# Filler products of TensorE ahead of x's transposes in a decoder layer on eight cores: thirteen whole ones in place of short, whole and interleaved ones

## Chip, cores and metric

The kernel runs on one Trainium2 chip, on all 8 cores. Each core takes one half (128 tokens) of one of four sequences. The time is the device time of the slowest core in microseconds, from one launch. TensorE's clock has two levels in the records, 1.2 and 2.4 GHz. The profile writes the granted clock as a share of the upper one.

## What is computed

One decoder layer with a normalisation ahead of each of three parts, cut to what matters:

```python
x = x + attn(layernorm(x), Wq, Wk, Wv, Wo, lambdas, gn_w, gn_b)   # differential attention, 16 heads, 4 KV heads, RoPE
x = x + routed(layernorm(x), token_ids, ctx, ctx, ctx)            # one of 4 blocks a token, by its id
x = x + moe(layernorm(x), router_w, gate_w, up_w, down_w, ...)    # 8 experts, top 2, and a shared one
# attn:
#   q, k, v = x @ Wq, x @ Wk, x @ Wv; rope on both halves of q and k
#   a1, a2 = softmax(q1 k1^T * s + mask), softmax(q2 k2^T * s + mask)
#   out = (a1 - lam * a2) v; group norm per head; out @ Wo
```

x is 4 x 256 x 256. The filler products compute nothing of this. They multiply a tile of ones into a bank of PSUM that is overwritten later.

## The kernel before

Each core computes keys, values and queries for all 256 tokens of its sequence (two blocks of 128, `NT` = 2), and everything after attention for its own 128. The order on every engine is written out by hand: one program for each of SyncE, GpSimd, ScalarE, VectorE and TensorE, tied by semaphores. Nothing is scheduled by a planner.

**The start.** SyncE issues the two halves of `x_in` first (L318), then constants and weights; ScalarE issues the weights of the keys and of the first queries (L511). While x travels, VectorE fills `filler`, a bf16 tile of ones (L720, L721), and TensorE multiplies it by itself: four short products of 128 columns (L1094), then seven whole ones of 512 (`warm(7, 7)`, L1096, recorded at L1085). They wait for nothing but the two memsets (`f_ready`).

**x.** For each block VectorE takes the statistics of a token (L735, L737) and subtracts the mean (L739, `a_xc`). TensorE transposes the block in two products (`transposed`, recorded at L1089) into a bank of PSUM and runs one whole filler behind them (`warm(7, 1)`). ScalarE copies the first transposed block to `xt` (L515), VectorE the second (L745). The scale 1/std is not applied to x. GpSimd computes it (L360, L362) and multiplies it into the tables of cosine and sine (L368).

**Projections and rotation.** TensorE computes keys and the first queries of both blocks (`projection`, L1107), then the others once their weights are there. VectorE multiplies the results by the tables (`rotate`, L772 and L777), for which it waits for TensorE's projection (`a_proj`) and for GpSimd's tables (`a_table`).

**GpSimd's own list.** Behind the tables GpSimd clears `kt` (L377), computes `gn` and `centre`, the masks of the routed part (`routes`, L392 to L401), and adds the halves of the rotated later queries (L408). Then comes `shift(0, 0)` (L416, L418): it takes VectorE's row maxima of the first scores and writes them into `stack_q`, split in two. TensorE's next transposes of queries (L1124) wait for it, and all four groups of attention follow from there. Later in the program, further fillers (`warm(WARM_BANK, n)`) stand between the group norm and the routed part. They are not touched.

Semaphore `f_ready` counts VectorE's memsets: 1 and 2 for the two pieces of `filler`, 3 for `ones`, which `summed` waits for.

Of the kernel before, what the change touches and what calls it, by code (L numbers as in the profile page):

```python
# [27 lines left out]
P = 128  # L28
# [38 lines left out]
def build(nc, a, out):  # L67
    ctx = ExitStack()
    with ctx:
        def sb(name, shape, dt=F32):  # L70
            return ctx.enter_context(nc.sbuf_tensor(name, shape, dt))

        def sem(name):
            return ctx.enter_context(nc.semaphore(name))
# [23 lines left out]
        filler = sb("filler", [P, 4 * P], BF16)  # L98
# [48 lines left out]
        with ExitStack() as attention:  # L147
# [25 lines left out]
        bank = ctx.enter_context(nc.psum_tensor("bank", [P, 8, 512], F32))  # L173
# [7 lines left out]
        f_ready, i_zero, i_ready, blk_ready, z_ready, c_ready = (  # L181
            sem(n) for n in ("f_ready", "i_zero", "i_ready", "blk_ready", "z_ready", "c_ready"))
# [10 lines left out]
        a_sum, a_pv, a_pv_read, a_inv = (  # L193
            sem("a_" + n) for n in ("sum", "pv", "pv_read", "inv"))
# [49 lines left out]
        def ring_use(g, i):  # L244
            if g == 0 and i in FIRST_USES:
                return FIRST_USES[i]
            return 4 + 10 * min(g, 2) + 8 * max(g - 2, 0) + i
# [7 lines left out]
        def taken(k):  # L255

            if k in QUERIES_DVE:
                return a_qt1, QUERIES_DVE.index(k) + 1
            return a_taken, k + 1 - sum(q < k for q in QUERIES_DVE)
# [35 lines left out]
        def at(j):  # L295

            return sum(n for _, n in HGROUPS[:j])
# [405 lines left out]
        def _(dve):  # L703
            steps, turn = [0], [0]

            def mark(ins):
                ins.then_inc(dve_done, 1)
                steps[0] += 1
# [8 lines left out]
                dve.tensor_copy(passed[:, k:k + 1], one_col)  # L717

            one_col = filler[:, 0:1]
            dve.memset(filler[:, 0:P], 1.0).then_inc(f_ready, 1)  # L720
            dve.memset(filler[:, P:], 1.0).then_inc(f_ready, 1)  # L721
            mark(dve.memset(one[:, :], 1.0))
            dve.memset(ones[:, :], 1.0).then_inc(f_ready, 1)
            mark(dve.memset(blk[:, :], 0.0))
# [356 lines left out]
        def _(pe):  # L1081
            def warm(b, n):

                for _ in range(n):
                    pe.matmul(bank[:, b, :], filler[:, 0:P], filler[:, :], start=True, stop=True)  # L1085

            def transposed(o, src, n):
                for c in range(n):
                    last = pe.transpose(o[:, c * P:(c + 1) * P], src[:, c * P:(c + 1) * P], ident[:, :])  # L1089
                return last  # L1090

            pe.wait_ge(f_ready, 1)
            for _ in range(4):
                pe.matmul(bank[:, 7, 0:P], filler[:, 0:P], filler[:, 0:P], start=True, stop=True)  # L1094
            pe.wait_ge(f_ready, 2)
            warm(7, 7)  # L1096

            pe.wait_ge(i_ready, 1)
            for t in range(NT):
                pe.wait_ge(a_xc, t + 1)  # L1100
                transposed(bank[:, XT_BANK[t], :], x_in[:, t, :], ND).then_inc(a_xt_mm, 1)
                warm(7, 1)

            def projection(t, o, w, cs=range(ND)):
                pe.wait_ge((a_xt0, a_xt1)[t], 1)
# [76 lines left out]
            def summed(g, s):  # L1182

                if g < NG - 1 or s == 0:
                    pe.wait_ge(a_kept, 2 * NT * g + NT * (s + 1))
                pe.wait_ge(*taken(ring_use(g, (S_01, S_11)[s] + 1)))
                if s == 0:
                    pe.wait_ge(*(f_ready, 3) if g == 0 else (a_inv, g))
                for h in range(REP):
                    dst = bank[VW * h:VW * (h + 1), SUM_BANK, :]  # L1190
                    if s == 0:
                        last = pe.matmul(dst, ones[:, :], probs_0[:, g % 2, h, :, :].rearrange("p l t -> p (l t)"),  # L1192
                                         start=True, stop=False, skip_group_check=True)
                    else:
                        last = pe.matmul(dst.rearrange("p (l t) -> p l t", l=2)[:, :, P:], ones[:, :],  # L1195
                                         probs_1[:, g % 2, h, :, :], start=False, stop=True, skip_group_check=True)
                if s == 1:
                    last.then_inc(a_sum, 1)
# [9 lines left out]
            def outputs(g):  # L1208
                for part in (summed, valued):
                    for s in range(NT):  # L1210
                        part(g, s)
# [52 lines left out]
            for g in range(NG - 1):  # L1264
# [25 lines left out]
                if g + 2 < NG:  # L1290
                    for t in range(NT):
                        queries(g + 2, t)
            shifted(NG - 1, 0)
            summed(NG - 2, 0)
            for l in range(2):
                scores_t(NG - 1, 0, l)
            shifted(NG - 1, 1)
            summed(NG - 2, 1)
            valued(NG - 2, 0)
            for l in range(2):  # L1300
# [235 lines left out]
```

## Time and profile before

| | us |
|---|---|
| three runs | 101.7, 99.5, 91.96 |
| median | 99.5 |
| the profiled execution | 91.93 |
| its span on the slowest core (core 1) | 90.2 |
| spans of the eight cores | 88.0 to 90.2 |
| TensorE busy on core 1 | 82.3 (91%) |
| VectorE, GpSimd, ScalarE busy | 64.8, 60.3, 48.4 |

The profiled execution's own time stands beside its span: 1.7 us lie before the first and behind the last instruction. All rows further down are of that execution. Times in them are from the span's start of the core named.

### The profile page before, as it was taken

The numbers are of one execution on the slowest core, as the hardware profiler recorded it, in microseconds if no ns is written. First come the engines' busy times: TensorE is split into PE (matmuls) and PEld (weight loads), VectorE is DVE, ScalarE is ACT, GpSimd is POOL, SyncE is SP. The second block draws the span as 40 slices with busy tenths as digits, with TensorE's granted clock in tenths as the row PEclk, the third lists the DMA queues.
The fourth block names the chain that finished last, engine by engine and source line by source line (L and its number), as shares of the span: only waits on it lengthen the run. The fifth ranks groups of instructions, "written<-read, shape, count | busy, mean of one in ns | idle before, by whom it ended". The sixth has DMA issues, their size and how long they took to land.

```text
span 90.2 us, 1754 instructions; the slowest of 8 cores (88.0 to 90.2 us)
## 1 busy us (share of the span) xinstructions
PE 82.3 (91%) x602; PEld 60.2 (67%) x602; DVE 64.8 (72%) x171; ACT 48.4 (54%) x99; POOL 60.3 (67%) x99
## 2 busy tenths in 40 slices
PE   5926997998999999999989999999999999999970
PEld 2216947766859567855654476749875989999950
DVE  5167299999796769958987699888644579856510
ACT  5010037997597849594964944741493644563300
POOL 5407989960189999899399734356997799980000
PEclk9996699999999999999999999999999999999999
DMA  0969999999899500000000000000000000000001
GB/s 5 228 178 286 316 282 345 330 330 345 271 348 278 167 0 7 0 0 0 4 0 0 7 0 0 0 0 7 0 0 0 0 0 4 0 7 0 0 0 58
DMA packets 5537, 8.58 MB, mean 95 GB/s; under 512 B 564, under 2 KB 4629, under 8 KB 5528
## 3 DMA queue, kind: packets, MB, share of 16 engines
q1 hardware_dynamic: 5240, 8.16, 29.9%
q10 hardware_dynamic: 288, 0.30, 1.0%
q8 instruction: 5, 0.08, 0.3%
q14 instruction: 4, 0.03, 0.1%
HBM read 8.33 MB, written 0.13 MB: 94 GB/s over the span
## 4 chain that ended last, share of the span: by engine, by line
PE 77%; DVE 9%; DMA 6%; issue 2%; POOL 2%; ACT 1%; SPq 0%; DVEq 0%
PE bank L1124 7%; PE bank L1166 6%; DMA x_in<-dram_x 6%; PE bank L1380 6%; PE bank L1151 5%; PE bank L1381 5%; PE bank L1107 4%; PE bank L1330 4%; PE bank L1148 4%; PE bank L1339 4%; PE bank L1192 3%; PE bank L1085 3%; PE bank L1175 3%; PE bank L1386 3%; PE bank L1320 2%; PE bank L1195 2%
## 5 line engine op out<-in xcount | busy, mean ns | idle before, releaser
L568 ACT ACTIVATE probs<-bank 128x512 f32<-128x512 f32 x24 | 13.2, 598 | 6.3 <-PE bank L1166 6.0
L815 DVE TENSOR_REDUCE nmax<-bank 128x2 f32<-128x512 f32 (+1 forms) x24 | 15.3, 681 | 1.2 <-PE bank L1151 1.1
L302 POOL TENSOR_TENSOR gu_lo<-gu,gu_hi 128x704 fp32r<-128x704 f32 x8 | 13.3, 1687 | 0.5 <-DVE y L943 0.5
L1151 PE MATMUL bank<-kt,qt 128*128 128x256 f32 (+1 forms) x32 | 11.5, 426 | 0.0
L1166 PE MATMUL bank<-qt,kt 128*128 128x512 f32 x24 | 9.5, 440 | 0.3 <-ACT qt L557 0.2
L1124 PEld LDWEIGHTS bank<-ident_r,stack_q 128*128 128x128 f32 x64 | 8.5, 190 | 1.3 <-issue 0.5
L1124 PE MATMUL bank<-ident_r,stack_q 128*128 128x128 f32 x64 | 8.9, 274 | 0.0
L444 POOL TENSOR_SCALAR_AFFINE_SELECT probs<-probs 128x512 f32<-128x512 f32 x14 | 8.6, 635 | 0.0
L1148 PE MATMUL bank<-mask,ident_b 128*128 128x256 bf16 (+1 forms) x24 | 7.6, 317 | 0.0
L1085 PE MATMUL bank<-filler 128*128 128x512 bf16 x20 | 7.2, 460 | 0.0
L1107 PE MATMUL bank<-wqkv,xt 128*128 128x128 f32 (+1 forms) x32 | 6.9, 377 | 0.0
L674 ACT ACTIVATE gate_t<-bank,half_b 128x176 f32<-128x176 f32 (+1 forms) x9 | 3.7, 424 | 5.5 <-PE bank L1386 4.5
L302 POOL TENSOR_TENSOR dn_lo<-dn,dn_hi 128x1024 fp32r<-128x1024 f32 (+1 forms) x3 | 6.6, 2219 | 0.0
L1151 PEld LDWEIGHTS bank<-kt,qt 128*128 128x128 f32 x32 | 6.3, 196 | 0.2
L574 ACT ACTIVATE gu_hi<-gu 128x704 fp32r<-128x704 f32 x8 | 6.2, 786 | 0.0
L1107 PEld LDWEIGHTS bank<-wqkv,xt 128*128 128x128 f32 x32 | 5.5, 243 | 0.7
L557 ACT ACTIVATE qt<-bank 128x512 fp32r<-128x512 f32 x8 | 4.8, 600 | 2.1 <-PE bank L1124 2.1
L1166 PEld LDWEIGHTS bank<-qt,kt 128*128 128x128 f32 x24 | 4.2, 190 | 2.4 <-ACT qt L557 1.2
L416 POOL TENSOR_SCALAR stack_q<-nmax 128x8 fp32r<-128x8 f32 x8 | 1.9, 238 | 5.5 <-DVE nmax L815 5.4
L1380 PE MATMUL bank<-gu_hi,xnt 128*128 128x352 f32 x16 | 5.5, 346 | 0.0
L1386 PE MATMUL bank<-gu_hi,xnt 128*128 128x352 f32 x16 | 5.2, 324 | 0.0
L1381 PE MATMUL bank<-gu_lo,xnt 128*128 128x352 f32 x16 | 5.2, 322 | 0.0
(198 smaller groups left out, 203.6 us busy)
## 6 DMA issues: line engine op xcount, KB each, us to landing
gu<-dram_gu SPq DMA_DIRECT2D x4, 704.0 KB, 12.8
dn<-dram_dn SPq DMA_DIRECT2D x1, 1664.0 KB, 19.0
ct<-dram_ctx SPq DMA_DIRECT2D x1, 1024.0 KB, 10.6
sgu<-dram_sgu SPq DMA_DIRECT2D x1, 712.0 KB, 9.4
wo<-dram_wo SPq DMA_DIRECT2D x1, 512.0 KB, 7.8
wqkv<-dram_wqkv SPq DMA_DIRECT2D x1, 384.0 KB, 6.3
x_in<-dram_x SPq DMA_DIRECT2D x2, 128.0 KB, 4.5
wqkv<-dram_wqkv ACTq DMA_DIRECT2D x1, 256.0 KB, 5.1
```

The costliest lines, as they stand in the source:

```text
L302: return engine.tensor_tensor(lo, w, hi.bitcast(F32), ALU.subtract)
L444: pool.affine_select(block, block, [[0, REP], [1, P]], ALU.is_ge, 0.0, base=0, channel_multiplier=-1).then_inc(a_kept, 1)
L568: act.activation(prob(g, s, t, l), ring_bank(k).rearrange("p (h s) -> p h s", h=REP), ACT.Exp, scale=DH ** -0.5).then_inc(a_taken, 1)
L815: dve.tensor_reduce(out, score_bank(g, i).rearrange("p (m s) -> p m s", m=n), AX_X, ALU.max, negate=True).then_inc(a_max, 1)
L1085: pe.matmul(bank[:, b, :], filler[:, 0:P], filler[:, :], start=True, stop=True)
L1107: last = pe.matmul(o, xt[:, c, t * P:(t + 1) * P], w[:, c, :], start=c == 0, stop=c == ND - 1)
L1124: last = pe.matmul(ring_bank(k)[:, h * P:(h + 1) * P], stack_q[:, t, REP * g + h, :, :, :].rearrange("p l v d -> p (l v d)"), ident_r[:, : ...
L1148: pe.matmul(diagonal, ident_b[:, :], mask[:, :].unsqueeze(1).to_broadcast([P, 2 * len(heads), P]), start=True, stop=False, skip_group_chec ...
L1151: last = pe.matmul(o[:, j, :, :], qt[:, REP * g + h, t * P:(t + 1) * P], kt[:, :, g, 0:n], start=False, stop=True, skip_group_check=True)
L1166: pe.matmul(o, kt[:, l, g, s * P:(s + 1) * P], qt[:, REP * g:REP * (g + 1), t * P:(t + 1) * P], start=not masked, stop=True, skip_group_ch ...
L1380: pe.matmul(o, lhs, rhs[0], start=start, stop=False, skip_group_check=True)
L1381: pe.matmul(o, lhs, rhs[1], start=False, stop=False, skip_group_check=True)
```

## The change

TensorE now runs thirteen whole fillers in a row as soon as `filler` is written, ahead of the transposes. The four short ones, and the one whole filler behind each pair of transposes, are gone. `filler` is written by one memset, so `f_ready` counts one less and the wait for `ones` is for 2.

```diff
@@ block.vector
-            dve.memset(filler[:, 0:P], 1.0).then_inc(f_ready, 1)
-            dve.memset(filler[:, P:], 1.0).then_inc(f_ready, 1)
+            dve.memset(filler[:, :], 1.0).then_inc(f_ready, 1)
...
@@ block.tensor
             pe.wait_ge(f_ready, 1)
-            for _ in range(4):
-                pe.matmul(bank[:, 7, 0:P], filler[:, 0:P], filler[:, 0:P], start=True, stop=True)
-            pe.wait_ge(f_ready, 2)
-            warm(7, 7)
+            warm(7, 13)

             pe.wait_ge(i_ready, 1)
             for t in range(NT):
                 pe.wait_ge(a_xc, t + 1)
                 transposed(bank[:, XT_BANK[t], :], x_in[:, t, :], ND).then_inc(a_xt_mm, 1)
-                warm(7, 1)
...
-                    pe.wait_ge(*(f_ready, 3) if g == 0 else (a_inv, g))
+                    pe.wait_ge(*(f_ready, 2) if g == 0 else (a_inv, g))
```

TensorE's list from its start to the transposes of the keys, before (L1094 and L1085 are fillers, L1089 the transposes of x, L1107 the projections, L1114 the keys):

```order
L1094 MATMUL bank<-filler 128x128 x4
L1085 MATMUL bank<-filler 128x512 x7
L1089 MATMUL bank<-ident,x_in 128x128 x2
L1085 MATMUL bank<-filler 128x512
L1089 MATMUL bank<-ident,x_in 128x128 x2
L1085 MATMUL bank<-filler 128x512
L1107 MATMUL bank<-wqkv,xt 128x128 x8
L1107 MATMUL bank<-wqkv,xt 128x384 x3
L1114 MATMUL bank<-ident_r,stack_k 128x128 x8
```

And the same place after the change, where the lines are L1084 for the fillers, L1088 for the transposes of x, and L1102 and L1109 for what follows:

```order
L1079 UNCONDITIONAL_BRANCH
L1084 MATMUL bank<-filler 128x512 x13
L1088 MATMUL bank<-ident,x_in 128x128 x4
L1102 MATMUL bank<-wqkv,xt 128x128 x8
L1102 MATMUL bank<-wqkv,xt 128x384 x3
L1109 MATMUL bank<-ident_r,stack_k 128x128 x8
```

All fillers stand ahead of the transposes now, and the projections follow the four transposes at once. From there on the list is the same.

VectorE's list at its start, the difference (`filler` is the tile of ones, `ones` that of the sums of attention):

```order
 L702 UNCONDITIONAL_BRANCH
-L720 MEMSET filler 128x128
-L721 MEMSET filler 128x384
-L722 MEMSET one 1x128
-L723 MEMSET ones 128x32
+L720 MEMSET filler 128x512
+L721 MEMSET one 1x128
+L722 MEMSET ones 128x32
```

The two pieces have become one, and nothing else moved. The lists of ScalarE, GpSimd and SyncE are the same.

## Rows read from the trace of the kernel before

**Rows 1.** Span and mean granted clock of each core.

```profile
core 0: 89.9 us, clock 0.981
core 1: 90.2 us, clock 0.981
core 2: 89.8 us, clock 1.000
core 3: 90.0 us, clock 0.978
core 4: 89.9 us, clock 0.981
core 5: 88.0 us, clock 1.000
core 6: 89.3 us, clock 1.000
core 7: 88.2 us, clock 0.998
```

**Rows 2.** The page of core 1: granted clock in tenths, in 40 slices of 2.26 us.

```profile
PEclk9996699999999999999999999999999999999999
```

**Rows 3.** Timeline of TensorE on core 1: start, length, line, count [idle before <- releaser].

```profile
1.52 2.83 PE L1085 MATMUL bank<-filler 128*128 128x512 bf16 x7
5.87 0.41 PE L1089 MATMUL bank<-ident,x_in 128*128 128x128 f32 x2 [1.52 <-DVE x_in L739]
6.11 0.38 PE L1085 MATMUL bank<-filler 128*128 128x512 bf16 x1
7.45 0.69 PE L1089 MATMUL bank<-ident,x_in 128*128 128x128 f32 x2 [0.96 <-DVE x_in L739]
```

**Rows 4.** The same of core 6.

```profile
1.52 3.18 PE L1085 MATMUL bank<-filler 128*128 128x512 bf16 x7
...
7.58 0.63 PE L1085 MATMUL bank<-filler 128*128 128x512 bf16 x1
```

**Rows 5.** Chain of work of core 5, later fillers: start, us, what.

```profile
52.75 0.86 PE bank L1085 x4
```

**Rows 6.** Stretch of core 1: us, busy of PE, PEld, DVE, ACT, POOL, clock, DMA.

```profile
7.30:10.60 3.30, 3.15 (x14) 2.99 (x15) 1.45 (x7) 0.20 (x1) 3.14 (x6) 0.50 1.02 289
```

**Rows 7.** Timelines of VectorE and GpSimd, first core 5, then core 1.

```profile
5.61 0.28 POOL L360 TENSOR_TENSOR var_a<-mv_a,const 128x2 f32<-128x2 f32 x1 [2.27 <-DVE mv_a L737]
...
8.12 0.42 DVE L772 TENSOR_TENSOR rope<-bank,table 128x256 f32<-128x256 f32 x1 [0.94 <-POOL table L368]
...
17.39 0.25 POOL L416 TENSOR_SCALAR stack_q<-nmax 128x8 fp32r<-128x8 f32 x1
...
7.16 0.28 POOL L360 TENSOR_TENSOR var_a<-mv_a,const 128x2 f32<-128x2 f32 x1 [3.83 <-DVE mv_a L737]
...
11.01 0.42 DVE L772 TENSOR_TENSOR rope<-bank,table 128x256 f32<-128x256 f32 x1 [1.72 <-PE bank L1107]
...
19.78 0.25 POOL L416 TENSOR_SCALAR stack_q<-nmax 128x8 fp32r<-128x8 f32 x1
```

**Rows 8.** Timeline of GpSimd on core 0.

```profile
17.77 0.25 POOL L416 TENSOR_SCALAR stack_q<-nmax 128x8 fp32r<-128x8 f32 x1
```

**Rows 9.** Stretches of core 0 (two rows), then of core 1.

```profile
17.10:20.40 3.30, 2.33 (x14) 1.49 (x12) 2.69 (x6) 3.00 (x5) 1.24 (x3) 1.00 1.00 343
20.50:23.80 3.30, 3.30 (x15) 3.03 (x14) 2.11 (x4) 1.08 (x2) 0.45 (x2) 0.50 0.98 303
...
17.10:20.40 3.30, 3.27 (x23) 2.33 (x21) 3.30 (x7) 3.17 (x5) 2.43 (x4) 1.00 0.99 328
```

**Rows 10.** Instructions on the tile filler, core 1: ns min/median/max, first and last start.

```profile
L720 DVE MEMSET filler<- x1: 165/165/165, 0.9 to 0.9; 128x128 bf16 x1
L721 DVE MEMSET filler<- x1: 378/378/378, 1.1 to 1.1; 128x384 bf16 x1
```

**Rows 11.** Timeline of TensorE on core 5.

```profile
5.89 0.44 PE L1089 MATMUL bank<-ident,x_in 128*128 128x128 f32 x2 [0.23 <-DVE x_in L739]
```

## The prediction

> **What bounds the kernel now.** I read the spans of the cores first, since the time is that of the slowest [rows 1]. Core 1 ends last at 90.2 us, and the fastest, core 5, at 88.0. The profiled execution took 91.93 us, so 1.7 lie around the span. The page's clock row of core 1 [rows 2] shows two slices at 0.6 in the first 15 us, and full clock elsewhere. So the second thing to read is TensorE by core up to 14 us.
>
> On core 1 the seven whole fillers take 2.83 us, and 3.18 on core 6 [rows 3, 4]. Whole fillers at the low level (1.2 GHz) last 0.63 each in the records and start 0.425 apart ((3.18 - 0.63) / 6). At the high level (2.4 GHz) one lasts 0.38 [rows 3], and four in a row take 0.86, 0.215 apart [rows 5]. Core 1 therefore rose to the high level at about 3.9 us. Core 6 had not risen at 7.58, where its last filler still takes 0.63. The granted clock of such early stretches reads 1.00 before the first change, so there I go by durations. The fillers of core 1 end at 4.35. TensorE then idles 1.52 us for the first half of x, runs two transposes and one filler, idles 0.96 for the second half [rows 3], and from 7.3 to 10.6 it is granted 0.50 [rows 6]. The second transposes and the projections fall into that stretch.
>
> The third view is the handover to VectorE and GpSimd. On core 5 the first rotation of the keys (L772) waits 0.94 us for GpSimd's table, on core 1 it waits 1.72 for TensorE's projections [rows 7]. The two tracks meet at L416, GpSimd's first shift of the queries. From GpSimd's first step on x (L360) to L416 it is 17.39 - 5.61 = 11.78 us on core 5, where GpSimd alone sets the pace, and 19.78 - 7.16 = 12.62 on core 1 [rows 7]. So the late, cold projections cost core 1 only 0.84. GpSimd's own chain covers the rest.
>
> The fourth view is what follows L416. From there to the end it is 90.22 - 19.78 = 70.4 on core 1, 88.0 - 17.4 = 70.6 on core 5, but 89.9 - 17.8 = 72.1 on core 0 [rows 1, 7, 8]. Core 0 is granted 0.50 from 20.5 to 23.8, after a stretch (17.1 to 20.4) in which TensorE was busy 2.33 of 3.30 us. Core 1 was busy 3.27 of the same stretch and kept its clock [rows 9]. Such a fall costs 1.6 us (72.1 - 70.5).
>
> **The change part by part.** (a) One memset of 512 columns in place of 128 and 384. These took 165 and 378 ns [rows 10], which is 0.83 ns a column more, so 0.48 us for 512. The fillers start near 1.4 instead of 1.1. VectorE has nothing else to do before x comes, so its own part costs nothing. The semaphore count (2 for 3) goes with it, at nothing.
>
> (b) Thirteen whole fillers, 6656 columns, for four short and nine whole, 5120. All cold they take 13 x 0.425 = 5.5 us and end at 6.95. With core 1's rise at 3.9, 5.9 are done cold and 7.1 follow at 0.215, so they end at 5.4. All of it lies ahead of `i_ready`, long given. Queued behind them on TensorE are the transposes. On core 1 the second half of x is centred at 7.4, so its transposes wait for nothing new. On core 5, whose clock was up by its second transposes at 5.89 (0.44 for two) [rows 11], the fillers end near 5.9 for a rise at 4.8, so the second transposes come 0.1 to 0.3 late. At worst (all cold, 6.95) they come 1.2 to 1.4 late. VectorE's wait of 0.94 covers the first part of that. Behind it there is more slack: L772 came 1.34 later after L360 on core 1 than on core 5 (11.01 - 7.16 against 8.12 - 5.61), and L416 only 0.84 later [rows 7], so 0.5 was absorbed. The cost on an early core lies between 0 and 0.3 (1.4 + 0.3 for a late rise, less 0.94 and 0.5), and I take 0, since such a core ends last only after a fall.
>
> (c) No filler between and behind the transposes. That frees two slots of 0.2 to 0.4 us on TensorE ahead of the projections. It is worth nothing where VectorE waits for the table, and up to 0.4 where it waits for TensorE. It is inside (d).
>
> (d) What the longer row buys is a clock that is up before the projections on every core. Before, the fillers end at 4.35 (core 1) or 4.70 (core 6), and core 1 gets its first half of x at 5.87. After, they end between 5.4 and 6.95, so TensorE is busy from 1.4 until x is there or nearly. Then core 1 goes by GpSimd's track: 0.84 less, 89.4. The nearest rows for the size of this are 11.78 and 12.62 [rows 7]. The bounds are 0 (the clock falls all the same) and 0.84.
>
> (e) What it gives back is the cover of the gap after 17 us. On the cores whose projections came late (1, 2, 4, 6), TensorE works through that gap, as core 1 does [rows 9]. On the early ones (0, 3, 5, 7) it idles there. Two of these four fell, cores 0 and 3: their spans are 1.7 to 2.0 over those of 5 and 7, and their mean clocks 0.981 and 0.978 [rows 1]. None of the late ones fell there (the 0.981 of cores 1 and 4 is the fall of [rows 6] and its like). After the change all eight are early. I put the chance that a core falls at 0.4, between the 2 in 8 of all and the 2 in 4 of the early ones.
>
> The sum for core 1: 90.2 - 0.84 = 89.4, or with a fall 91.0. Core 4 (89.9 before) ends at 89.1, or 90.7 with a fall. Core 6 (89.3) ends at 89.0, since its projections were less late and I estimate 0.3 of gain there, or at 90.6. Cores 0 and 3 stay at 89.9 and 90.0 with their falls and would be 88.3 without. The slowest of eight is then 91.0 with chance 0.4, 90.6 or 90.7 with 0.6 x (1 - 0.6 x 0.6) = 0.38, and 89.4 to 90.3 otherwise (core 2 falling, or an early core). The mean is 0.4 x 91.0 + 0.38 x 90.7 + 0.22 x 89.9 = 90.6. With the 1.7 around it this is 92.3, 0.4 over the profiled 91.93. That is no change that can be told: a measurement of this kernel tells about 2%, 1.8 us.
>
> The median of the three runs shown is 99.5 and they lie from 91.96 to 101.7. Two of them are 8 to 11% above the profiled one, and nothing in its trace tells why. Nothing in the change reaches it. I forecast the execution like the profiled one, and let the range reach to those.
>
> One rule of the Trainium skill speaks against (c). "TensorE: Matmul & The Clock Gate", Part 4, says that transposes through TensorE do not count as busy for the clock gate as matmuls do. By that rule, removing the fillers beside the transposes would let the clock of a core with late x fall again. The trace cannot separate this: core 1's clock fell with fillers there, but after two idle waits [rows 3, 6]. By the rule (d) would be worth 0 on core 1 and the time 91.9; by the rows it is 0.84. It is the third rival.
>
> **The rivals.** *The gain stands.* No core that gets x late falls at 20 us, and the slowest span is 89.4 (core 1) to 90.0 (an early core that fell): 91.1 to 91.7 us. For it: six of eight cores did not fall before. Against it: the gap after 17 us is on all cores now.
>
> *The latest core falls.* This ends on the slower side. Its place is the gap between the last first-group scores and L416, its price 1.6 us on the core with the latest x, and it decides as soon as that core's low stretch begins at 20 to 22 us: 91.0 + 1.7 = 92.7, slower by 0.8 (1%). A second fall of the same core, or fillers that delay its transposes, would add up to 0.8: 93.5. For it: two of four early cores. Against: it must hit one particular core.
>
> *The change does not do what it says.* Between the end of the fillers and late x there is still an idle stretch (5.4 to 7.4 on core 1 but for two transposes), so the clock falls there as it did. Then the projections come late as now, the gap after 17 us stays covered, and the time is 91.9. For it: rows 3 and 6. Against: the first idle stretch shrinks from 1.52 to about 0.4 us.
>
> **How the numbers follow.** Gains and falls balance to within 0.6 us of 92.3 (the slowest core is a middle one, or an early one that fell): 0.4. The gain stands: 0.2. The latest core falls: 0.25. The change does not steady the clock: 0.15. The forecast's own range is 91.1 to 93.3. The low end of the full range takes in a slowest core with earlier x (0.5 us less than here): 90.6. The high end reaches to runs like the other two shown: 101. None of the cases alone passes 2% either way. What is left for that is x arriving earlier or later than here by a us, and the spread of the runs: 0.08 faster, 0.08 slower, 0.84 the same.
>
> **What would show it.** Right: 13 fillers from about 1.4, ending between 5.4 and 6.95, with the later ones at 0.215 apart; no core granted 0.50 between 7 and 11; L360 to L416 11.6 to 11.9 us on all cores, those with late x too; VectorE's wait before L772 ending on GpSimd's table; TensorE idle after 17 us on all; and one to four cores with a low stretch starting at 19 to 22, each with 72 from L416 to the end against 70.5. Wrong: (d) if the core with the latest x still shows 12.6; (e) if no core falls at 20 us or if the slowest one has no fall; (b) if L772 on the slowest core waits for TensorE. If a core's clock falls at another place, the sum has missed a term.

## The result and the profile after

| | before | after |
|---|---|---|
| runs, us | 101.7, 99.5, 91.96, 92.19, 101.64 | 100.61, 100.99, 99.99, 100.82, 101.43 |
| median | 99.5 | 100.82 |
| the profiled execution | 91.93 | 100.61 |
| its slowest span | 90.2 (core 1) | 98.9 (core 5) |

The comparison leaves out runs that it holds for disturbed, and so sets runs of after near 100 against the two of before near 92. It gives 1.093, with a 95% interval from 1.075 to 1.112: slower by 9%. With all five runs on either side the loss is smaller: the medians are 1.3 us apart and the means 3.4 (97.4 and 100.8). Three of the five runs of before lie near 100 as well. Further runs of before show that it has the same event as after, only less often.

The cores of the changed kernel, one by one, answer to [rows 1]:

```profile
core 0: 97.2 us, clock 0.837
core 1: 98.7 us, clock 0.836
core 2: 97.7 us, clock 0.833
core 3: 97.1 us, clock 0.835
core 4: 98.2 us, clock 0.836
core 5: 98.9 us, clock 0.825
core 6: 98.2 us, clock 0.836
core 7: 98.1 us, clock 0.836
```

Before, the lowest mean clock of a core was 0.978. Here they are all at 0.82 to 0.84. The clock row of the page (core 5, 40 slices) shows where:

```profile
PEclk9999975788888888888888888888888888888888
```

Up to 12 us the row reads full, where [rows 2] had its two slices at 0.6. From there on it is 0.8 to the end, but for the slices around 16 us, and no row of before shows that level. The stretches of core 0 give the level (us, busy of PE, PEld, DVE, ACT, POOL, clock, DMA share, GB/s):

```profile
7.20:11.20 4.00, 3.96 (x22) 2.85 (x22) 3.21 (x12) 0.93 (x3) 3.84 (x8) 1.00 0.99 308
...
12.60:16.00 3.40, 3.40 (x22) 2.76 (x21) 2.91 (x6) 3.15 (x5) 3.16 (x6) 0.81 1.04 329
...
20.00:40.00 20.00, 19.95 (x142) 14.72 (x146) 15.15 (x27) 13.70 (x26) 14.94 (x29) 0.81 0.50 160
40.00:60.00 20.00, 20.00 (x192) 11.18 (x185) 15.23 (x36) 11.69 (x26) 11.25 (x18) 0.81 0.00 1
```

0.81 is neither of the two levels (1.2 and 2.4 GHz) but a third. All eight cores reach it between 11.4 and 12.6 us and keep it to the end, but for a stretch of core 5 at 0.50 (14.7 to 18.1), which ends at 0.81 again.

The clock of the front stage went as forecast, its gain did not come. TensorE, VectorE and GpSimd of core 1 (start, us, what):

```profile
1.51 5.73 PE L1084 MATMUL bank<-filler 128*128 128x512 bf16 x13 [1.51 <-DVE filler L720]
7.03 0.78 PE L1088 MATMUL bank<-ident,x_in 128*128 128x128 f32 x4
8.16 3.96 PE L1102 MATMUL bank<-wqkv,xt 128*128 128x128 f32 x22 [0.35 <-ACT xt L515]
...
9.77 0.42 DVE L771 TENSOR_TENSOR rope<-bank,table 128x256 f32<-128x256 f32 x1 [0.65 <-PE bank L1102]
...
6.43 0.28 POOL L360 TENSOR_TENSOR var_a<-mv_a,const 128x2 f32<-128x2 f32 x1 [3.10 <-DVE mv_a L736]
...
19.30 0.25 POOL L416 TENSOR_SCALAR stack_q<-nmax 128x8 fp32r<-128x8 f32 x1
```

Thirteen fillers stand in one row against [rows 3]. The projections ahead of the keys' transposes are eleven instructions, and the trace has two records for each, hence x22. They took 3.96 us at the full level, where [rows 6] had 14 products in 3.3 us at 0.50. VectorE still waits for the projections, 0.65 us against 1.72 [rows 7]. From L360 to L416 it is 19.30 - 6.43 = 12.87 us, where it was 12.62, since part of it runs at 0.81 now.

The price is read from L416 to the end of the span. On core 1 it is 98.7 - 19.3 = 79.4 us, and it was 70.4 [rows 1, 7]: 9.0 more. Over the cores 79.3 to 80.0 stand against the 70.5 of those of before that kept their clock there, so 8.8 is the usual price. That is the whole of the loss against the runs near 92: 92 + 9 = 101.

### The profile page after: what moved, and what is told of

It is laid out like the page before. It is cut to its first block, busy times and chain, and to the rows that moved or that the text cites. A ratio compares the mean times of both kernels' runs of the same rounds, so it can differ in the third digit from the quotient of the medians.

```text
span 98.9 us, 1753 instructions; the slowest of 8 cores (97.1 to 98.9 us)
## 1 busy us (share of the span) xinstructions
PE 92.7 (94%) x602; PEld 67.9 (69%) x602; DVE 65.0 (66%) x170; ACT 48.8 (49%) x99; POOL 60.0 (61%) x99
## 4 chain that ended last, share of the span: by engine, by line
PE 87%; DVE 5%; DMA 4%; issue 2%; DVEq 0%
PE bank L1119 8%; PE bank L1161 8%; PE bank L1146 7%; PE bank L1375 6%; PE bank L1376 5%; PE bank L1143 5%; PE bank L1187 5%; PE bank L1325 5%; PE bank L1334 4%; PE bank L1170 4%; PE bank L1102 4%; DMA x_in<-dram_x 4%; PE bank L1084 3%; PE bank L1381 3%; PE bank L1173 2%; PE bank L1190 2%
## 5 line engine op out<-in xcount | busy, mean ns | idle before, releaser
L1146 PE MATMUL bank<-kt,qt 128*128 128x256 f32 (+1 forms) x32 | 13.8, 504 | 0.0
L1119 PEld LDWEIGHTS bank<-ident_r,stack_q 128*128 128x128 f32 x64 | 10.1, 222 | 1.0 <-issue 0.4
L1161 PE MATMUL bank<-qt,kt 128*128 128x512 f32 x24 | 10.4, 480 | 0.1
L1119 PE MATMUL bank<-ident_r,stack_q 128*128 128x128 f32 x64 | 9.9, 296 | 0.0
L1084 PE MATMUL bank<-filler 128*128 128x512 bf16 x24 | 8.3, 476 | 1.5 <-DVE filler L720 1.5
L1143 PE MATMUL bank<-mask,ident_b 128*128 128x256 bf16 (+1 forms) x24 | 9.1, 379 | 0.0
L1146 PEld LDWEIGHTS bank<-kt,qt 128*128 128x128 f32 x32 | 7.9, 246 | 0.9 <-issue 0.5
L416 POOL TENSOR_SCALAR stack_q<-nmax 128x8 fp32r<-128x8 f32 x8 | 1.9, 239 | 7.9 <-DVE nmax L814 7.7
L1102 PE MATMUL bank<-wqkv,xt 128*128 128x128 f32 (+1 forms) x32 | 6.6, 358 | 0.0
L1084 PEld LDWEIGHTS bank<-filler 128*128 128x128 bf16 x24 | 2.9, 127 | 4.6 <-issue 2.5
L1375 PE MATMUL bank<-gu_hi,xnt 128*128 128x352 f32 x16 | 6.0, 377 | 0.0
L1014 DVE SCALAR_TENSOR_TENSOR gate_a<-gate_t,bank 128x176 f32<-128x176 f32 (+1 forms) x9 | 3.1, 356 | 4.0 <-ACT gate_t L674 4.0
## 6 DMA issues: line engine op xcount, KB each, us to landing
gu<-dram_gu SPq DMA_DIRECT2D x4, 704.0 KB, 12.6
```

What stands on the lines that cost most here:

```text
L1102: last = pe.matmul(o, xt[:, c, t * P:(t + 1) * P], w[:, c, :], start=c == 0, stop=c == ND - 1)
L1119: last = pe.matmul(ring_bank(k)[:, h * P:(h + 1) * P], stack_q[:, t, REP * g + h, :, :, :].rearrange("p l v d -> p (l v d)"), ident_r[:, : ...
L1143: pe.matmul(diagonal, ident_b[:, :], mask[:, :].unsqueeze(1).to_broadcast([P, 2 * len(heads), P]), start=True, stop=False, skip_group_chec ...
L1146: last = pe.matmul(o[:, j, :, :], qt[:, REP * g + h, t * P:(t + 1) * P], kt[:, :, g, 0:n], start=False, stop=True, skip_group_check=True)
L1161: pe.matmul(o, kt[:, l, g, s * P:(s + 1) * P], qt[:, REP * g:REP * (g + 1), t * P:(t + 1) * P], start=not masked, stop=True, skip_group_ch ...
L1375: pe.matmul(o, lhs, rhs[0], start=start, stop=False, skip_group_check=True)
```

## The experiments

Every run lists the mean clock of each core. In all of them neighbouring cores (0 and 1, 2 and 3, 4 and 5, 6 and 7) fell together or not at all. So I count **low pairs**, four chances in each run: both cores have a mean clock under 0.92, mostly 0.82 to 0.85, where all others are at 0.96 or more. A run with no low pair takes 91 to 94 us in most kernels, one with any takes 99 to 102. The kernels went to four chips, four kernels at a time, with runs of the kernel before on each chip:

| chip | kernel | runs | median us | low pairs |
|---|---|---|---|---|
| 1 | before | 11 | 100.53 | 14 of 44 |
| 1 | before, again | 6 | 100.48 | 6 of 24 |
| 1 | 13 fillers of zeros | 7 | 100.70 | 20 of 28 |
| 1 | 13, and those between kept | 8 | 100.61 | 23 of 32 |
| 1 | row of before, none between | 6 | 91.87 | 1 of 24 |
| 2 | before | 11 | 100.24 | 11 of 44 |
| 2 | no fillers | 6 | 91.74 | 0 of 24 |
| 2 | 9 fillers | 6 | 100.37 | 12 of 24 |
| 2 | 20 fillers | 6 | 93.36 | 1 of 24 |
| 2 | 13, other queries late | 6 | 95.39 | 0 of 24 |
| 3 | before | 23 | 92.14 | 1 of 92 |
| 3 | 16 fillers | 12 | 91.90 | 0 of 48 |
| 3 | 13, projections wait for the table | 6 | 101.06 | 9 of 24 |
| 3 | 13, x times zero | 12 | 91.91 | 0 of 48 |
| 3 | 13, all held back | 6 | 102.03 | 4 of 24 |
| 4 | before | 29 | 92.27 | 7 of 116 |
| 4 | changed kernel again | 8 | 100.67 | 13 of 32 |
| 4 | 13, x times zero | 12 | 91.47 | 0 of 48 |
| 4 | 16 fillers | 14 | 92.54 | 3 of 56 |
| 4 | no fillers | 12 | 91.73 | 0 of 48 |

In its first five runs the changed kernel had 18 low pairs of 20. On which chip is not recorded.

### Is it the kernel or the run? (chip 1)

**The kernel before, unchanged:**

> The kernel before, unchanged, for the clocks of every core in five timed runs. The changed kernel had the granted clock at 0.81 of full from about 12 us to the end on all cores of the profiled run, and its five runs took 99.99 to 101.43 us. Kernel before: 91.96, 92.19, 99.5, 101.64, 101.7. Theory A (all cores of a die at full clock in the projections bring on the 0.81 level): some runs near 92 with all cores at 0.98 to 1.00, some near 100 with one die or both near 0.83. Theory B (chance, the change has no part in it): the same mixture, and the share of groups of cores that fall is like that of the changed kernel, 8 or 9 of 10 dies.

Five of six runs had a low pair, all near 100.5; the sixth took 92.32. So the median of 99.5 shown ahead of the prediction is the ordinary time of the kernel before on such a chip, and the profiled 91.93 the rarer one. The kernel before has the fall too, on the first two chips in a quarter to a third of its pairs.

**The fillers' data:**

```diff
-            dve.memset(filler[:, :], 1.0).then_inc(f_ready, 1)
+            dve.memset(filler[:, :], 0.0).then_inc(f_ready, 1)
```

> The changed kernel with filler full of zeros in place of ones. The fillers keep TensorE busy but toggle nothing in its data. Theory A (what counts is that every core comes to the projections and the first scores at full clock at the same time): no difference, mean clock 0.83 on most cores, 99 to 101.5 us. Theory C (the products of the fillers themselves are the load that brings the level down): the cores stay at 0.98 to 1.00 and most runs take 90 to 92.5 us.

20 of 28 low, every run at 100.0 to 101.5. Ones or zeros in the fillers make no difference to be seen.

**The fillers between the transposes, put back:**

```diff
+                warm(7, 1)
```

> Thirteen whole fillers ahead, but the one filler behind each pair of transposes kept, fifteen in all. Theory D (taking the fillers between away is what does it): like the kernel before, runs near 92 among them. Theories A and C: like the changed kernel, 99 to 102 us in all or nearly all runs.

23 of 32 low. Their removal is not the cause.

**Only that removal** (the four short and seven whole ones ahead stay as before):

```diff
-                warm(7, 1)
```

> The kernel before (four short and seven whole fillers) without the fillers behind the transposes. Theory D: like the changed kernel, 99 to 102 us in all runs, clock 0.83. Theory A: more cores fall to the low level between 7 and 11 us or rise late, so more runs near 92 than before; projections later by up to a us on a core.

One of 24 low, median 91.87, against 14 of 44 for the kernel before beside it. The two parts of the change work against each other: the removal alone makes falls rare, the longer row makes them the rule. On core 1 of this kernel the clock was at 0.50 from 7.3 to 10.7 us, and most of the projections ran in that stretch:

```profile
7.20 5.52 PE L1106 MATMUL bank<-wqkv,xt 128*128 128x128 f32 x22
```

### Length of the row and place of the projections (chip 2)

**No fillers, nine, twenty,** each with none between (the edit for nine; the others put 20 there, or leave the line and its wait out):

```diff
-            warm(7, 13)
+            warm(7, 9)
```

> The changed kernel without any filler ahead of the transposes (those later in the program stay). Pairs of neighbouring cores (0-1, 2-3, 4-5, 6-7) fall to 0.82 together: 18 of 20 pairs in the changed kernel, 20 of 72 in the kernel before, 1 of 24 without the fillers between. Theory A (a pair falls when both its cores run the projections at full clock): TensorE starts cold with x and is low through the projections on all cores, so 0 of 24 pairs fall and all runs take 90.5 to 93 us. Theory F (a low clock early only puts the fall off; it comes once both cores are high and busy, anywhere): 10 or more of 24 pairs fall, later than 12.5 us, runs of 97 to 101 us.

> Nine whole fillers ahead in place of thirteen, none between. Theory A: they end near 5.3 at the low clock, up to 1.5 us ahead of x, so between the changed kernel (90% of pairs) and the one with 4 short and 7 whole and none between (4%): 20 to 60% of pairs fall. Theory G (the count of filler products decides): 9 whole are the 9 whole of before, so 28% or fewer.

> Twenty whole fillers ahead. They end at 7.0 to 8.4 us, the clock is high on all cores at the projections, which come up to 1.5 us later. Theory A: 80% or more of the pairs fall, at 12.5 to 14 us, and runs take 100 to 102.5 us.

Without fillers no run had a low pair. The ratio to the runs of before without one is 0.999 (0.989 to 1.009), and the median is 91.74 where the kernel before had 100.24. Nine gave 12 of 24. Its cores show both kinds side by side:

```profile
core 0: 96.8 us, clock 0.835
core 1: 97.4 us, clock 0.834
core 2: 88.1 us, clock 1.000
core 3: 89.9 us, clock 0.997
core 4: 89.5 us, clock 0.997
core 5: 88.3 us, clock 0.999
core 6: 97.4 us, clock 0.835
core 7: 98.4 us, clock 0.824
die 0 (median of its cores): 93.3 us, clock 0.916
```

The projections of its cores 0, 1 and 3:

```profile
6.26 4.09 PE L1102 MATMUL bank<-wqkv,xt 128*128 128x128 f32 x22
...
6.83 3.96 PE L1102 MATMUL bank<-wqkv,xt 128*128 128x128 f32 x22
...
7.52 5.45 PE L1102 MATMUL bank<-wqkv,xt 128*128 128x128 f32 x22
```

In the pairs that fell both cores had projected at the full level. In pairs 2-3 and 4-5 one core had not (5.45 and 5.51 us), and they stayed up. Twenty was expected to fall as thirteen does, or more, and fell once in 24. In the profiled execution all cores projected at the full level, but later, core 1 as follows:

```profile
9.01 3.96 PE L1102 MATMUL bank<-wqkv,xt 128*128 128x128 f32 x22 [0.35 <-ACT xt L515]
```

That contradicts "full clock at the projections" as the whole condition. Its ratio is 1.016 (1.004 to 1.028), which fits the delay of the longer row.

**The other queries' projections behind the keys' transposes:**

```diff
-            pe.wait_ge(s_wq, 16)
-            projection(0, bank[:, QB_BANK[0], 0:QB], w_qb).then_inc(a_proj, 1)
-            projection(1, bank[:, QB_BANK[1], 0:QB], w_qb, range(ND - 1))
             pe.wait_ge(c_ready, 2)
             keys(0)
             keys(1)
+            pe.wait_ge(s_wq, 16)
+            projection(0, bank[:, QB_BANK[0], 0:QB], w_qb).then_inc(a_proj, 1)
+            projection(1, bank[:, QB_BANK[1], 0:QB], w_qb, range(ND - 1))
```

> The changed kernel with the projections of the later queries (two products of 384 columns and one half, fp32) moved behind the transposes of the keys. The clock is high as in the changed kernel, but the stretch from 7 to 11 us is less dense. Theory A1 (it is the dense fp32 stretch at 7 to 11 us at full clock on both cores of a pair that brings the fall): fewer pairs fall, under 50%. Theory A2 (it is full clock as such in the first 12 us): 80 to 100% fall as in the changed kernel. Where none falls the order costs 0 to 1.5 us.

None of 24, with thirteen fillers. It isn't free: TensorE idles where those products stood, and core 1 is at 0.50 for 6.8 us (us, busy as above, clock):

```profile
11.50:18.30 6.80, 6.58 (x19) 4.49 (x19) 2.07 (x7) 1.51 (x4) 4.29 (x7) 0.50 1.00 311
```

The ratio is 1.038 (1.032 to 1.045). It fits that the unbroken stretch of projections matters, but the falls to 0.50 changed with it, so it does not show that. Nor did the changed kernel itself run on this chip.

### Timing, data, and a chip that seldom falls (chips 3 and 4)

**Sixteen; a wait ahead of the projections; all engines held back.** One line carries each: sixteen for thirteen; with thirteen, TensorE's first projection waits for GpSimd's second table; with thirteen, every engine waits for three large memsets of VectorE at the start.

```diff
-            warm(7, 13)
+            warm(7, 16)
...
+            pe.wait_ge(a_table, 2)
...
+            dve.wait_ge(go, 3)
```

> Sixteen whole fillers ahead. Measured so far, pairs of cores that fall to 0.82: 9 fillers 12 of 24, 13 fillers 18 of 20, 20 fillers 1 of 24, though with 20 every core is at full clock through the projections. With 16 the projections start about 0.7 us later than with 13. Theory T (a pair falls when both cores run the projections at full clock within the first 11 to 12 us): between 13 and 20, some 40 to 80% of pairs. Theory A as first stated (full clock at the projections, whenever): over 80%.

> Thirteen fillers as in the changed kernel, but TensorE waits for GpSimd's second table (8.4 to 9.2 us) before the projections. They then stand at about 8.6 to 12.5 us, as with 20 fillers, without the seven further fillers. Theory T (the time or the place beside the other engines decides): 0 to 20% of pairs fall; runs 93 to 95 us, since the projections come 1.3 us late. Theory H (it is the seven more fillers at full clock that keep the load steady and so save the pair): 80% or more fall, runs of 100 to 103 us.

> The changed kernel with a start held back on every engine until VectorE has cleared three tiles (about 5 us), so everything, transfers too, moves later together. Theory T1 (time since the start of the program decides; the projections at 12 to 16 us come too late to bring the fall): under 20% of pairs fall, 96 to 98 us in the undisturbed runs. Theory T2 (what runs beside the projections decides, as transfers and GpSimd's and VectorE's work): 80% or more of pairs fall, 105 to 107 us.

On this chip the kernel before had one low pair in 92, so the 0 of 48 of sixteen says nothing alone. The other two do, since each keeps thirteen fillers. They had 9 and 4 of 24 beside that 1 of 92. So neither a pause ahead of the projections nor a start some 5 us later removes the fall. By number, 4 of 24 lies under the 20% that was expected if the time since the start decides. That bound was set for a chip on which the kernel falls often, so it settles nothing here.

The profiled executions of both had no low pair, but the mean clocks of the others tell when they fell. In the changed kernel's trace core 1 has 0.836 over 98.7 us, so 98.7 x 0.164 = 16.2 us of clock are missing, and it fell at 12.4. With the start held back, a low core has 0.845 over 104.2, and 104.2 x 0.155 is 16.2 too. So it was low for as long, and fell 5.5 us later, near 18. That is an estimate, and it gives 17.4 to 18.6 for seven of the eight low cores. The projections ended at 16.9 to 17.9 in the profiled execution of this kernel, against 10.8 to 12.1 in that of the changed one: the fall moved with the program.

**x times zero:**

```diff
-                dve.tensor_scalar(x_in[:, t, :], x_in[:, t, :], mv_a[:, t, 0:1], None, ALU.subtract)
+                dve.tensor_scalar(x_in[:, t, :], x_in[:, t, :], 0.0, None, ALU.mult)
```

> The changed kernel with x multiplied by zero where its mean is taken off, so that attention works on zeros (queries, keys, values and scores are zero; the later parts work on x itself). Same instructions at the same times. Theory E (the fall answers to what the products toggle, an electric load): 0 to 20% of pairs fall, runs near 91.5 us. Theory K (it answers to busy time of TensorE alone, whatever the data): 80% or more of pairs fall, 100 to 101 us.

None of 48, again on the chip that seldom falls. This and sixteen needed the changed kernel beside them, so all went to a fourth chip together:

> The changed kernel unaltered, as the control of the three beside it on one chip: in the last batch the kernel before had 1 low pair of neighbouring cores in 92, against 11 to 14 in 44 in the two batches ahead of it, so the chips differ and the kernels of that batch had no row of thirteen beside them. If the fall is what the row of thirteen brings on any chip: over half of the pairs low, median 99.5 to 101.5. If it needs a chip like the first two: on a chip where the kernel before has under 1 in 20 low, this one has few too and lies at 91 to 93.

> Thirteen fillers, x replaced by zero times x, so the same instructions at the same places run on zeros from the projections on; the fillers keep their data. If the fall comes from the power that x's products draw: no pair low, 91 to 93, while the unaltered row of thirteen beside it has over half low. If it comes from the order and timing of instructions alone: as many low pairs as the control, 99.5 to 101.5.

> Sixteen fillers instead of thirteen; all else as changed. Twenty had 1 low pair in 24, nine had 12 in 24. If the fall needs the start of the projections at full clock before about 9 us: fewer low pairs than the control, between the two, with a median of 92 to 100.5. If the length of the row doesn't matter: as many as the control.

> No fillers ahead of the transposes and none between. It had no low pair in 24. If the early rise of the clock is the cause, none to 2 in 48 here, median 91.3 to 92.5, 7 to 9 us below the kernel before wherever that one has low pairs in most runs. If the last batch's chip explains its result: as many as the kernel before.

The changed kernel again: 13 low pairs of 32, all eight runs above 100, while 23 of the 29 runs of the kernel before had none (7 pairs of 116). So the effect belongs to the kernel, and how often either kernel falls differs from chip to chip. With the same instructions on a zero x: 0 of 48. Sixteen: 3 of 56, like the kernel before. No fillers: 0 of 48, ratio 0.9985 (0.995 to 1.002).

The execution of the changed kernel profiled here has pairs 0-1 and 2-3 up, the others down:

```profile
core 0: 89.9 us, clock 0.979
core 1: 88.6 us, clock 1.000
core 2: 90.7 us, clock 0.978
core 3: 88.3 us, clock 0.997
core 4: 98.5 us, clock 0.836
core 5: 98.3 us, clock 0.836
core 6: 97.4 us, clock 0.837
core 7: 98.1 us, clock 0.836
```

The scores of cores 1 and then 4 (ns min/median/max):

```profile
L1161 PE MATMUL bank<-qt,kt x24: 390/398/585, 20.1 to 48.4; 128*128 128x512 f32 x24
...
L1161 PE MATMUL bank<-qt,kt x24: 431/435/662, 21.3 to 53.4; 128*128 128x512 f32 x24
```

And the same stretch on cores 0 and 4:

```profile
20.00:40.00 20.00, 19.70 (x162) 13.98 (x165) 16.49 (x30) 14.82 (x28) 15.17 (x29) 1.00 0.53 169
...
20.00:40.00 20.00, 19.93 (x141) 14.82 (x140) 15.61 (x28) 13.38 (x25) 13.92 (x25) 0.81 0.54 168
```

TensorE is as busy at either level and completes 162 products or 141.

### What the profiled executions show together

I read the 22 projections and the falls in all 18 profiled executions (before, after and the sixteen kernels). Counted by pairs, with random x, a start not held back and the other queries not moved:

| projections of the pair | pairs | fell |
|---|---|---|
| one core or both at the low level for some of them (4.7 us or more) | 25 | 0 |
| both full (up to 4.4 us), both begun by 8.3 us | 20 | 15 |
| both full, one begun at 8.5 us or later (sixteen, twenty) | 11 | 0 |

In all 15 the first core's fall came 0.1 to 0.8 us after the later core of the pair had finished its projections, and the other core's stands 0.2 behind it (each core's times are from its own start). With nine fillers that was at 11.2 at the earliest, with thirteen at up to 12.9, with the start held back near 18 by the estimate above: the fall goes with the projections, not with a time of the launch. This is a count over kernels and partly over chips, not an experiment of its own.

It leaves out what the profiled executions don't show. Those of the kernel before, of none between, of the wait for the table, of sixteen and of twenty have no low pair, though other runs of these kernels have. So the two noughts say that these pairs stayed up, not that such pairs can't fall. What bears the first line is nine, with both kinds in one execution, and the kernel without fillers, with no low pair in any of its 18 runs. The third line rests on sixteen and twenty alone, four of its pairs on the chip that seldom falls. The four pairs with the start held back were all full, begun at 12.6 to 13.9, and none fell in that execution. The eight pairs profiled on zero x were all full and begun by 8.1 us, and none fell.

Two low pairs don't fit the place behind the projections. Both are of the kernel before. In a run on the first chip (100.55 us) cores 6 and 7 have 0.913 and 0.912 over 92.6 and 93.4 us, so about 8 us of clock are missing. In one on the fourth (100.06 us) cores 4 and 5 have 0.877 and 0.876, and about 12 are missing. Against the 16.2 us of a pair that falls at 12 us, that puts their falls near 50 and 33 us, an estimate. In both runs the other pair of the same die was low for longer (0.818 to 0.836). No trace shows such a fall.

The Trainium skill, "TensorE: Matmul & The Clock Gate", Part 1 ("Seeing it yourself"), tells of a peak-current limiter that takes a whole die of four cores to 13/16 of 2.4 GHz once a third core on it runs dense matmuls, and that depends on the data. 13/16 is 0.8125, and the level here is 0.81; zero x brought no fall in 96 pairs, 48 of them beside 13 low pairs of 32 with the real x: in both the runs agree. In the unit they don't. Die 0 of the kernel with nine fillers had cores 0 and 1 at 0.83 and cores 2 and 3 at 1.00. Nor is dense work on all cores enough: the first profiled execution without fillers has all eight cores at 0.997 to 1.000 over spans of 88.1 to 89.8 us, and TensorE is busy for 19.7 to 19.9 of the 20 us from 20 to 40 on each of them, on core 0 as follows:

```profile
20.00:40.00 20.00, 19.69 (x162) 14.27 (x166) 16.38 (x29) 15.07 (x29) 15.28 (x29) 1.00 0.50 163
```

## Why the prediction was wrong

The step that failed is a sentence on the two longer runs shown: "nothing in its trace tells why. Nothing in the change reaches it." I took them for a state of the chip and forecast an execution like the profiled one. The change reaches them. It raised the low pairs from a quarter or a third (the kernel before on the first two chips) to 18 of 20 in its first five runs, on the fourth chip from 7 of 116 to 13 of 32, and one low pair sets the time. The spread of 10 us in the times of before was the largest term in sight, and the sum left it out. Of its size something could have been said: two of three runs had it. The prediction's own last sign, a fall at another place that the sum has missed, is what came: at 11.4 to 12.6 us on all eight cores.

The other steps:

- (a) The fillers start at 1.51, not near 1.4. Cost nothing.
- (b) They end between 5.9 and 7.2 us (5.4 to 6.95 forecast). On core 1 the clock rose only at 7.4, so its row is all cold, and such a row ends at 1.51 + 5.73 = 7.24: the forecast had the start 0.1 too early and the last filler at 0.425, where it lasts 0.63. L771 waited for TensorE on all eight cores, 0.65 to 1.11 us, also on those where GpSimd's table had ended the wait. On the slowest core, 5, it was 0.94, which was named as a sign against (b).
- (c) The fillers between were put down at nothing on their own. Their removal alone took the low pairs from 14 of 44 to 1 of 24. It is the good half of the change, and the sum saw none of it. The third rival, that the clock falls beside late transposes, did not come behind thirteen fillers. Behind the short row it did: in the profiled executions cores 1, 2 and 3 fell to 0.50 at 7.2 to 7.8 us without the fillers between, and cores 1 and 4 at 7.2 and 7.3 with them (before).
- (d) No core was at 0.50 between 7 and 11 us: right. From L360 to L416 it took 11.8 to 13.2 us where 11.6 to 11.9 was forecast, also because part of it runs at 0.81. On the four cores of the fourth chip's execution that stayed up it took 11.8 on the two that kept the full clock, and 12.2 and 12.5 on the two that fell to 0.50 at 14.5 and 15.0 us. So 0.84 is an upper bound, and a later fall took part of it back.
- (e) Those two falls came ahead of L416 and not at 19 to 22 us. From L360 to the end these cores took 83.2 and 83.3 us, the other two 82.2 and 82.4: 0.8 to 1.0, not 1.6. Only 0.1 to 0.6 of it lies behind L416 (71.0 and 70.8 against 70.4 and 70.7). Place and size were both wrong.

The full clock that (d) wanted at the projections came ahead of what hurt: it was worth at most 0.84 us on one core, and the fall behind it costs 8.8. Of the rivals none had this level or this place. The time came out at the upper end of the range, which reached there because of the runs shown and not by a step of the sum. Without a low pair the change would be worth about nothing, as the sum said. Its instructions on zero x took 91.5 and 91.9, within 1% of the kernel before.

What is shown: the longer row brings the 0.81 level far more often than the row of before, on the same chip and with the same data; the level is the whole loss; zero data in x removes it; and ahead of each profiled fall both cores of the pair had projected at the full clock. That this is the condition of the fall is argued, from the count above. That current is the reason is argued too, from the data and the level. The two late falls show that the projections are not its only place. Open is why twenty fillers hardly fall (1 of 24), although both cores of each profiled pair project at full clock. A wait ahead of the projections did not do the same, so lateness alone isn't it. Whether the fillers' longer stretch at the full level makes the difference wasn't tried.

**The best version** is the one without any fillers: 91.7 us on both chips, no low pair in 72. It beats the changed kernel by 8.9 us on the fourth chip (91.73 against 100.67), and the kernel before by 8.5 on the second (91.74 against 100.24) and by 0.5 on the fourth, where most runs of before had no low pair either. The fillers bought nothing that a run without a low pair shows, since GpSimd's track to L416 covers cold projections but for the 0.84.

## What to carry to other kernels

Where the times of a kernel fall into two groups, find out which group is the ordinary one and what differs in the mean clocks of the cores, before forecasting on the profile of either. A change that warms the clock earlier is worth only what the next engine's track leaves open (here 0.84 us), and should be compared by how many runs fall, on more than one chip, not by one profile. Try the kernel without its warm-up products as well: cover that was right when it was written may have become a cost.

## What the runs showed of the hardware

- Clocks at 0.81 come by pairs of neighbouring cores: in 212 runs none had one core of a pair low and the other not.
- In every trace with the level it stays for the 85 to 87 us to the end of the launch, but for stretches at 0.50, and TensorE comes back from these to 0.81. It cost 8.8 us from L416 on. Had all 70.5 us grown with the clock (by 1/0.8125), they would have become 86.8, so by this estimate about half was absorbed. The scores went from 398 to 435 ns and not to 490.
- Chips differ: the same kernel had 14 of 44 low pairs on one and 1 of 92 on another.
- In the traces without fillers some 70 us of dense attention and experts on eight cores at full clock did not bring the level. In all 15 pairs whose fall a trace shows it came behind the 4 us of projections near the start. Two pairs of the kernel before fell later, near 33 and 50 us by their mean clocks.
